# Moving the second half's output projection of an attention pipeline from step 3 to step 4

## The chip, the cores and the metric

The kernel runs on one core of a Trainium2 chip. The metric is the device time in microseconds (us) of one execution, the median of several runs. The engines are TensorE (PE in the profile, its weight loads PEld), VectorE (DVE), ScalarE (ACT), GpSimd (POOL) and SyncE (SP), which issues the DMAs.

## The reference

Two transformer blocks over 4 sequences of 1024 tokens with 128 features. The change lies in the attention of the second block:

```python
h = rms_norm(x, norm_weight)
qkv = h @ w_qkv.T                      # 16 heads of 64
q, k = apply_rope(q), apply_rope(k)
k = concatenate([persist_mem, k]); v = concatenate([persist_mem, v])   # 4 more keys
scores = q @ k.T * scale               # causal over 1024 queries
attn = softmax(scores)
out = (attn @ v) @ w_out.T
x = layernorm(x + out)
```

Ahead of it stand the first attention (16 heads of 8), a feed-forward and a SwiGLU layer, behind it a layer of 8 experts.

## The kernel before

The program runs its stages one behind the other: projection, `attention0`, `out_proj0`, `ffn0`, `swiglu`, `attention1`, `moe`. The change is in `attention1`.

**Pairs.** `attention1` takes the 16 heads of each of 4 sequences two at a time, so there are 32 pairs. `pairs` calls each engine's `body(n, p, before, ahead)` once for each pair and once more at the end. One call works on four pairs at once: for the pair `ahead` (n + 1) it projects q, k and v and applies the rotation; for the pair `n` it computes scores with queries in the partitions and takes row maxima; for the pair `before` (n - 1) it computes the scores again with keys in the partitions (scoresT), their exponentials, the product with v and the sums; and for the pair `past` (n - 2) it finishes the second half. A half, c = 0 or 1, is 512 of the 1024 queries. The half c = 1 of a pair is normalised and projected in the call after the one that computed it.

**Steps.** A call goes through steps m = 0 to 13, and each engine's program is this order written out by hand: `SCORES_AT`, `QK_AT`, `NORM_AT`, `OUT_AT` and the other tables say at which m a piece stands. An engine works strictly in its order; between engines there are only semaphores. At every step TensorE (from line 1131) issues `scores_t(before)` of this m, then the `scores` of this m, then `proj_qk`, then `proj_out(past, 1)` if m is `OUT_AT[1]`, and last `pv` of m - 2. VectorE (from line 1332) issues `add` of m - 2 (line 1330, sums exponentials in SBUF), then the row `maxima` (line 1290) of the scores of this m, then `rotate`, `normalise`, `add_out(past, 1)` (line 1312, adds the projected 512 tokens in PSUM to `x_tok`).

**The ring.** All that TensorE writes for VectorE goes through a ring `sa` of two PSUM buffers of 1024 columns: q and k projections, scores, output projections, v. `sa_use` takes the next buffer, and waits until VectorE has freed the use before the last one. So use number u waits for the end of VectorE's work on use u - 2. VectorE frees them in the same order. The uses around the change, in their order before it:

| use | step | TensorE writes | VectorE frees it by |
|---|---|---|---|
| 0, 1 | 1, 2 | `proj_qk` of q, k | `rotate`, ends with STREAM_SHUFFLE, line 1261 |
| 2 | 3 | `scores(0, 0)`, lines 1052 to 1056 | `maxima`, line 1290, three and one more for the 4 extra keys |
| 3 | 3 | `proj_out(past, 1)`, line 1127, 4 matmuls | `add_out`, line 1312 |
| 4 | 4 | `scores(0, 1)`, 512 columns | `maxima`, line 1290 |
| 5 | 4 | `scores(0, 2)`, 644 columns, and a small v product, line 1059 | `maxima` and a copy |
| 6 | 5 | `scores(0, 3)` | `maxima` |

**GpSimd** has three large operations in a call: `low_k` for each of two heads (line 1403, 64 x 1024, SBUF to SBUF), and `sine_q` for the pair ahead (line 1392, 128 x 1024, SBUF to SBUF). They follow ScalarE's copies of the rotated k (line 1182) and each other.

The pair ahead exists for the calls n = 2 to 30, the 29 calls in which every part of a call is there including `past`. In n = 31 nothing is projected ahead and `sine_q` is missing; the call behind it has neither scores nor projections.

Of the kernel before, what the change touches and what calls it, by code (L numbers as in the profile page):

```python
# [789 lines left out]
def attention1(nc, d, k, hT, x_tok):  # L790
# [44 lines left out]
    QK_AT = {1: 0, 2: 1}  # L835
    TURN_AT, LAST_MAX_AT = (10, 13), 12

    SUMS_AT, NORM_AT, OUT_AT = 7, (9, 1), (11, 3)
    STACKS_AT = {0: [(0, 0)], 1: [(0, 1)], 2: [(1, 1), (0, 2)], 3: [(1, 0)], 4: [(1, 2)], 5: [(0, 3)], 6: [(1, 3)]}
    STACK_NO = {piece: k + 1 for k, piece in enumerate(x for m in sorted(STACKS_AT) for x in STACKS_AT[m])}  # L840

# [874 lines left out]
def program(nc, d, out):  # L1716

    scratch_q = nc.dram_tensor("q_parts", [B * NG, HG, 3 * HD0, S], BF16, kind="Internal").ap()
    scratch_k = nc.dram_tensor("k_parts", [B * NG, HG, 5 * HD0, S], BF16, kind="Internal").ap()
    with ExitStack() as ctx:  # L1720
        tensor = lambda n, s, t=F32: ctx.enter_context(nc.sbuf_tensor(n, s, t))
        x_tok = tensor("x_tok", [P, NT, D])

        k = {"ident": tensor("ident", [P, P]), "eps": tensor("eps", [P, TC]), "mhalf": tensor("mhalf", [P, TC]),
             "vecs": tensor("row_vecs", [P, 8, D])}
        with nc.sbuf_tensor("post", [P, B * NG, S], F32) as post:
            with nc.sbuf_tensor("v_g", [P, B * NG, S // P, HG * HD0], F32) as v_g:
                project_qkv(nc, d, scratch_q, scratch_k, v_g)
                attention0(nc, d, k, x_tok, scratch_q, scratch_k, v_g, post)
            with nc.sbuf_tensor("x1b", [P, NT, D], F32) as x1b, nc.sbuf_tensor("x1T", [P, TOK], F32) as x1T:  # L1730
                out_proj0(nc, d, k, post, x_tok, x1b, x1T)
                ffn0(nc, d, k, x_tok, x1b, x1T)
        hT = tensor("hT", [P, TOK])
        swiglu(nc, d, k, x_tok, hT)
        attention1(nc, d, k, hT, x_tok)
        moe(nc, d, k, x_tok, out)
# [59 lines left out]
```

## Time and profile before

| | us |
|---|---|
| runs | 2878.0, 2877.7, 2874.68 (median 2877.7) |
| profiled execution | 2876.7 |
| its span, first to last instruction | 2874.3 |
| TensorE busy | 2566.0 (89%) |
| VectorE busy | 2144.6 (75%) |
| ScalarE busy | 1621.7 (56%) |
| GpSimd busy | 412.6 (14%) |

The profile is one execution. A row of a timeline gives the start from the beginning of the span, the duration, the engine, the line, the operation, what it writes and reads, the shape and how many instructions were merged; square brackets hold the idle time of the engine before it and what ended it. Durations of instructions that follow each other overlap a little, so the time between two starts is the better measure of what an instruction takes of its engine. The granted clock of TensorE is 1.00 at 2.4 GHz and 0.50 at 1.2 GHz.

### The profile page before, as it was taken

The numbers are of one execution on the slowest core, as the hardware profiler recorded it, in microseconds if no ns is written. First come the engines' busy times: TensorE is split into PE (matmuls) and PEld (weight loads), VectorE is DVE, ScalarE is ACT, GpSimd is POOL, SyncE is SP. The second block draws the span as 40 slices with busy tenths as digits, with TensorE's granted clock in tenths as the row PEclk, the third lists the DMA queues.
The fourth block names the chain that finished last, engine by engine and source line by source line (L and its number), as shares of the span: only waits on it lengthen the run. The fifth ranks groups of instructions, "written<-read, shape, count | busy, mean of one in ns | idle before, by whom it ended". The sixth has DMA issues, their size and how long they took to land. (4 is left out here: it accounts for less than half of the span.)

```text
span 2874.3 us, 46482 instructions
## 1 busy us (share of the span) xinstructions
PE 2566.0 (89%) x14656; PEld 1450.5 (50%) x14656; DVE 2144.6 (75%) x3564; ACT 1621.7 (56%) x2716; POOL 412.6 (14%) x544
## 2 busy tenths in 40 slices
PE   4788888888586589999999999999999969999998
PEld 2111111111553345555555555555555548888888
DVE  5999999999665699888988899888998632222232
ACT  2899999999331145555555555555555434444343
POOL 0000000000332222221222112221222000000000
PEclk7899999999897789999999999999999979999999
DMA  5411011100000100000000000000000010000000
GB/s 158 95 34 34 21 29 33 33 16 1 2 8 9 43 21 12 21 20 20 19 11 20 20 20 10 20 20 20 20 10 20 1 66 5 5 5 5 5 5 8
DMA packets 37991, 66.48 MB, mean 23 GB/s; under 512 B 4957, under 2 KB 22502, under 8 KB 37386
## 3 DMA queue, kind: packets, MB, share of 16 engines
q1 hardware_dynamic: 37898, 65.24, 8.1%
q8 instruction: 58, 0.95, 0.1%
q14 instruction: 35, 0.29, 0.0%
HBM read 37.70 MB, written 10.49 MB: 17 GB/s over the span
## 5 line engine op out<-in xcount | busy, mean ns | idle before, releaser
L357 DVE TENSOR_REDUCE s_neg_max<-s_scores 128x1 f32<-128x1024 f32 x512 | 598.3, 1215 | 37.5 <-PE s_scores L298 30.3
L382 ACT ACTIVATE s_exps<-s_scores,s_neg_max 128x1024 f32<-128x1024 f32 x512 | 568.8, 1113 | 59.2 <-DVE s_neg_max L357 55.9
L1202 ACT ACTIVATE s_exps<-s_scoresT 128x512 f32<-128x512 f32 (+3 forms) x640 | 279.5, 466 | 263.8 <-PE s_scoresT L1083 132.6
L1290 DVE TENSOR_REDUCE s_max<-s_scores 128x1 f32<-128x132 f32 (+7 forms) x512 | 369.8, 752 | 42.2 <-PE s_scores L1053 38.2
L298 PE MATMUL s_scores<-s_q_stack,s_k_stack 96*128 96x512 bf16 x1024 | 315.0, 394 | 84.9 <-ACT s_exps L382 50.2
L1330 DVE TENSOR_TENSOR s_exp_sum<-s_exp_sum,s_exps 128x1024 f32<-128x1024 f32 (+4 forms) x384 | 344.0, 896 | 14.2 <-PE s_outT L1105 7.2
L1079 PE MATMUL s_scoresT<-s_q,s_kHH 128*128 128x512 f32 (+3 forms) x768 | 329.5, 429 | 3.6 <-ACT s_exps L1202 1.6
L1583 ACT ACTIVATE s_hT<-s_ps_h,s_b 128x512 f32<-128x512 f32 x288 | 193.0, 688 | 232.7 <-PE s_ps_h L1516 231.9
L1670 DVE SCALAR_TENSOR_TENSOR s_acc<-s_ps_o,s_gates,s_acc 128x128 f32<-128x128 f32 x256 | 72.1, 345 | 308.7 <-PE s_ps_o L1529 308.7
L312 PE MATMUL s_post_acc<-s_exps,s_v_scaled 128*32 128x512 f32 x2048 | 277.3, 615 | 22.5 <-ACT post L372 21.8
L298 PEld LDWEIGHTS s_scores<-s_q_stack,s_k_stack 96*128 96x128 bf16 x1024 | 61.1, 98 | 427.7 <-ACT s_exps L382 376.9
L1529 PE MATMUL s_ps_o<-s_w,s_hT 128*128 128x128 f32 x2304 | 274.9, 276 | 0.0
L1529 PEld LDWEIGHTS s_ps_o<-s_w,s_hT 128*128 128x128 f32 x2304 | 268.5, 192 | 8.5
L1079 PEld LDWEIGHTS s_scoresT<-s_q,s_kHH 128*128 128x128 f32 x768 | 146.5, 191 | 245.5 <-issue 133.5
L1080 PE MATMUL s_scoresT<-s_q,s_kL 128*128 128x512 f32 (+3 forms) x768 | 266.7, 347 | 0.0
L1105 PE MATMUL s_outT<-s_exps,s_v 128*64 128x512 f32 (+3 forms) x1280 | 255.7, 487 | 0.0
L1052 PE MATMUL s_scores<-s_kHH,s_q 128*128 128x512 f32 (+3 forms) x768 | 235.4, 386 | 6.6 <-DVE s_max L1290 2.8
L1052 PEld LDWEIGHTS s_scores<-s_kHH,s_q 128*128 128x128 f32 x768 | 137.0, 197 | 42.6 <-DVE s_max L1290 20.3
L1403 POOL TENSOR_TENSOR s_kL<-s_qk,s_kHH 64x1024 fp32r<-64x1024 f32 x64 | 151.3, 2365 | 5.1
L1080 PEld LDWEIGHTS s_scoresT<-s_q,s_kL 128*128 128x128 f32 x768 | 146.1, 190 | 9.9 <-issue 0.2
L1026 PE MATMUL s_scores<-s_h_batch,s_w 128*128 128x512 f32 x256 | 126.9, 619 | 25.7 <-DMA s_h_batch<-hT 22.6
L1182 ACT ACTIVATE s_q<-s_qk 64x1024 fp32r<-64x1024 f32 x128 | 134.7, 1053 | 15.7 <-DVE s_qk L1276 13.3
(196 smaller groups left out, 3789.6 us busy)
## 6 DMA issues: line engine op xcount, KB each, us to landing
s_h_batch<-hT SPq DMA_DIRECT2D x32, 512.0 KB, 3.3
s_q_stack<-q_parts SPq DMA_DIRECT2D x48, 192.0 KB
s_k_stack<-k_parts SPq DMA_DIRECT2D x48, 192.0 KB
s_w<-qkv_wT SPq DMA_DIRECT2D x32, 192.0 KB, 2.4
k_parts<-s_qk_parts SPq DMA_DIRECT2D x40, 128.0 KB, 2.4
q_parts<-s_qk_parts SPq DMA_DIRECT2D x24, 128.0 KB, 2.4
s_w<-w1T SPq DMA_DIRECT2D x1, 2304.0 KB, 9.0
s_w<-w2T SPq DMA_DIRECT2D x1, 2304.0 KB
```

What stands on the lines that cost most here:

```text
L298: last = nc.tensor.matmul(ps[n % RING][:, half * CH:(half + 1) * CH], ks[p][:, h, (u % QG) * P:(u % QG + 1) * P], qs[p][:, h, half * CH:(h ...
L312: last = nc.tensor.matmul(po[32 * h:32 * h + 32, half * CH:(half + 1) * CH], vz[:, u % RING, h, :], e[:, u % RING, h, half * CH:(half + 1) ...
L357: nc.vector.tensor_reduce(nm[:, u % RING, h:h + 1], ps[n % RING][:], AX, ALU.max, negate=True).then_inc(max_ready, 1)
L382: nc.scalar.activation(e[:, u % RING, h, :], ps[n % RING][:], ACT.Exp, bias=nm[:, u % RING, h:h + 1], accum_out=den[:, u % RING, h:h + 1]) ...
L1052: last = nc.tensor.matmul(s[:, col + a:col + b], qi, kHH[p][h][:, first + a:first + b], start=True, stop=(b < keys))
L1079: nc.tensor.matmul(s[:, 0:n_q], kHH[p][h][:, keys], q1[p][h][:, at], start=True, stop=False)
L1080: last = nc.tensor.matmul(s[:, 0:n_q], kL1[p][h][:, keys], q2[p][h][:, at], start=False, stop=not diag)
L1105: last = nc.tensor.matmul(po[c][rows(h), qs], v[p][:, j, h, :], e_of[:, h, 0:n_q], start=(j == 0), stop=not tail, skip_group_check=True)
L1202: nc.scalar.activation(out[:, 0:n_q], stp[r][:, 0:n_q], ACT.Exp, scale=SCALE).then_inc(st_free, 1)
L1290: last = nc.vector.tensor_reduce(dst, src, AX, ALU.max)
L1330: nc.vector.tensor_tensor(esum[c][:, :, to], esum[c][:, :, to], e[RANK[m] % EB][:, :, of], ALU.add).then_inc(add_done, 1)
L1529: last = nc.tensor.matmul(ps_o[r][:, t, :], hT[r][:, f, tok], w2[:, e, f, :], start=(e > 0 and f == 0), stop=(f == NF - 1))
```

## The change

`OUT_AT` holds the step of the output projection of half 0 (of the pair `before`) and of half 1 (of the pair `past`). The second number becomes 4.

```diff
-    SUMS_AT, NORM_AT, OUT_AT = 7, (9, 1), (11, 3)
+    SUMS_AT, NORM_AT, OUT_AT = 7, (9, 1), (11, 4)
```

TensorE's `proj_out(past, 1)` moves from behind `scores(0, 0)` of step 3 to behind `scores(0, 2)` of step 4, and VectorE's `add_out(past, 1)` from behind the maxima of step 3 to behind the maxima of step 4. Every operation stays; the ring's order becomes q, k, (0, 0), (0, 1), (0, 2), output projection, (0, 3). ScalarE, GpSimd and SyncE issue what they did, in the same order.

## Rows read from the trace of the kernel before

**Rows 1.** The page, part 1: busy time of each engine, whole span.

```profile
PE 2566.0 (89%) x14656; PEld 1450.5 (50%) x14656; DVE 2144.6 (75%) x3564; ACT 1621.7 (56%) x2716; POOL 412.6 (14%) x544
```

**Rows 2.** Busy time by stretch: 29 pairs; one pair from TensorE's scoresT of step 5 on.

```profile
core 0: us, PE busy (x) PEld busy (x) DVE busy (x) ACT busy (x) POOL busy (x), PEclk, DMA share, GB/s
1079.00:2249.00 1170.00, 1156.94 (x6502) 670.87 (x6501) 1051.90 (x1423) 633.46 (x1104) 248.01 (x232) 1.00 0.05 18
...
1336.29:1361.14 24.85, 24.85 (x152) 14.66 (x150) 23.39 (x33) 10.44 (x20) 0.00 (x0) 1.00 0.08 29
```

**Rows 3.** Waits of TensorE over the 29 pairs: total, times, longest.

```profile
PE s_scores L1127 <- DVE s_t_sin L1261: 12.0, 29, 0.5
```

**Rows 4.** Timeline of the pair, TensorE: start us, us, engine, line.

```profile
1331.50 1.15 PE L1127 MATMUL s_scores<-s_out_w,s_oT 128*128 x8 [0.48 <-DVE s_t_sin L1261]
...
1332.58 0.87 PE L1105 MATMUL s_outT<-s_exps,s_v 128*64 128x388 f32 x4
...
1334.41 0.39 PE L1052 MATMUL s_scores<-s_kHH,s_q 128*128 128x512 f32 x1
...
1334.83 0.56 PE L1052 MATMUL s_scores<-s_kHH,s_q 128*128 128x512 f32 x2
...
1335.70 0.66 PE L1105 MATMUL s_outT<-s_exps,s_v 128*64 128x260 f32 x4
...
1336.29 0.50 PE L1079 MATMUL s_scoresT<-s_q,s_kHH 128*128 128x512 f32 x1
```

**Rows 5.** The same timeline, VectorE.

```profile
1329.98 1.32 DVE L1261 STREAM_SHUFFLE s_t_sin<-s_scores 128x1024 f32<-128x1024 f32 x1
...
1331.18 1.92 DVE L1330 TENSOR_TENSOR s_exp_sum<-s_exp_sum,s_exps 128x776 f32<-128x776 f32 x1
...
1334.03 0.15 DVE L1290 TENSOR_REDUCE s_pm_max<-s_scores 128x2 f32<-128x8 f32 x1
1334.10 0.67 DVE L1312 TENSOR_TENSOR x_tok<-x_tok,s_scores 128x512 f32 x1
...
1334.70 1.21 DVE L1330 TENSOR_TENSOR s_exp_sum<-s_exp_sum,s_exps 128x520 f32<-128x520 f32 x1
...
1335.83 1.41 DVE L1290 TENSOR_REDUCE s_max<-s_scores 128x1 f32<-128x512 f32 x2
```

**Rows 6.** The same timeline, GpSimd.

```profile
1329.90 2.37 POOL L1403 TENSOR_TENSOR s_kL<-s_qk,s_kHH 64x1024 fp32r<-64x1024 f32 x1
...
1332.44 2.92 POOL L1392 TENSOR_TENSOR s_t_sin<-s_t_sin,s_rope 128x1024 f32<-128x1024 f32 x1 [0.16 <-POOL s_kL L1403]
```

**Rows 7.** Groups by shape, VectorE, 29 pairs: the 512-wide maxima.

```profile
L1290 DVE TENSOR_REDUCE s_max<-s_scores 128x1 f32<-128x512 f32 x58 | 39.4, 680 | 0.0
```

**Rows 8.** Timeline of the last pair, which has no next pair.

```profile
2254.00 2.34 POOL L1403 TENSOR_TENSOR s_kL<-s_qk,s_kHH 64x1024 fp32r<-64x1024 f32 x1
...
2254.91 2.26 DVE L1330 TENSOR_TENSOR s_exp_sum<-s_exp_sum,s_exps 128x776 f32<-128x776 f32 x1 [1.16 <-PE s_outT L1105]
...
2261.03 0.69 DVE L1330 TENSOR_TENSOR s_exp_sum<-s_exp_sum,s_exps 128x520 f32<-128x520 f32 x1
```

**Rows 9.** Stretches where TensorE waits longer: attention0, last pairs, experts.

```profile
100.00:700.00 600.00, 521.69 (x2898) 95.26 (x2900) 566.73 (x603) 567.39 (x980) 28.94 (x121) 0.99 0.12 26
2249.00:2315.00 66.00, 62.07 (x327) 35.04 (x327) 37.50 (x52) 34.59 (x65) 6.17 (x7) 0.92 0.00 1
2365.00:2860.00 495.00, 480.14 (x3224) 433.79 (x3223) 136.05 (x564) 218.01 (x322) 15.69 (x26) 0.98 0.02 5
```

**Rows 10.** Waits of TensorE in the first of those stretches.

```profile
PE s_post_acc L312 <- ACT post L372: 21.8, 15, 1.5
```

**Rows 11.** Waits of TensorE in the second.

```profile
PE s_scoresT L1079 <- ACT s_exps L1202: 1.6, 2, 1.3
PE s_scoresT L1120 <- DVE s_exp_sum L1330: 1.4, 2, 1.1
```

**Rows 12.** Waits of TensorE in the third.

```profile
PE s_ps_t L1537 <- DVE s_x L99: 10.8, 6, 1.8
```

## The prediction

> **What bounds the kernel now.** I read the page first: TensorE is busy for 89% of the span, VectorE for 75% [rows 1]. These are averages over seven stages, so next I cut out the stretch that the edit touches. The 29 full calls of `attention1` stand between 1079 and 2249 us: 1170 us, 40.34 us a call, TensorE busy for 1156.9 of them, granted clock 1.00 [rows 2]. TensorE sets the pace there, and what it loses the kernel loses. VectorE is close behind, 1051.9 of 1170 us.
>
> The waits of TensorE in these calls are nearly one single wait: line 1127, the output projection that is moved, waits for the shuffle of `rotate`, 29 times, 12.0 us in all, 0.41 us a call [rows 3]. So at first sight the edit removes 12 us.
>
> Then I read one call as a timeline, TensorE, VectorE and GpSimd beside each other. On TensorE the projection starts at 1331.50, having stood still from 1331.02; the scoresT of step 5 start at 1336.29 [rows 4]. On VectorE the same stretch has no gap at all: the shuffle, an addition of 1.92 us, the maxima of (0, 0), `add_out`, an addition of 1.21 us, the maxima of (0, 1) and (0, 2) [rows 5]. Here VectorE is the late one, and TensorE keeps pace only because the ring's order happens to give it a buffer each time. From 1336.29 to the end of the call TensorE is busy 24.85 of 24.85 us [rows 2], so nothing lost before this point is caught up behind it.
>
> **Why VectorE is late there.** Both additions are slow. The same shape of 520 takes 0.69 us in the last call, where GpSimd does nothing beside it [rows 8], and 1.21 us here [rows 5]. The other starts at 1331.18, while GpSimd's line 1403 runs until 1329.90 + 2.37 = 1332.27, and ends at 1333.10, 0.83 us after it; the second starts at 1334.70 while line 1392 runs until 1332.44 + 2.92 = 1335.36, and ends at 1335.91, 0.55 us after it [rows 5, 6]. In the last call an addition that starts at 2254.91 lasts 2.26 us and ends 0.83 us after GpSimd's 2254.00 + 2.34 [rows 8]. So such an addition does its work only once GpSimd's operation is over. The shuffle and `add_out`, which have an operand in PSUM, take their usual 1.32 and 0.67 us under a running GpSimd operation [rows 5, 6].
>
> The Trainium skill, page "SBUF — State Buffer", section "Who interferes with whom", says the same of VectorE instructions with two SBUF inputs against GpSimd instructions that read SBUF, and that the second to start "fully blocks"; the trace agrees, 1.21 against 0.69 us. Were it a sharing of bandwidth, the sum below would be that of the third rival.
>
> This matters for the edit. Before it, `add_out` lies inside the time in which the second addition would be blocked anyway: the addition begins at 1334.70 and is done at 1335.91; begun at 1334.10 it would be done at 1335.91 too. Moving `add_out` out of that shadow frees nothing on VectorE in step 3.
>
> **The change part by part.** No instruction is added or removed, no DMA, and nothing on ScalarE, GpSimd or SyncE; moved are the 8 records of line 1127 on TensorE (1331.50 to 1332.58, 1.08 us start to start [rows 4]) and one `add_out` of 0.67 us [rows 5]. What counts is the ring. An interval from VectorE's end to TensorE's start is 0.20 us: the shuffle ends at 1331.30, the projection starts at 1331.50 [rows 4, 5].
>
> *Step 3.* TensorE is ready at 1331.02 and no longer takes a buffer, so `pv` starts then. Removed: 0.48 us here, 0.41 on the mean.
>
> *Step 4.* `pv` and the scoresT take 1334.41 - 1332.58 = 1.83 us, so (0, 1) starts at 1332.85. It now waits for the k buffer, free since 1331.30: no wait. It takes 1334.83 - 1334.41 = 0.42 us, so (0, 2) is due at 1333.27 [rows 4]. Now it must wait for the maxima of (0, 0), free at 1334.03 + 0.15 = 1334.18 [rows 5]. Nothing upstream of these maxima moves. It starts at 1334.38: **first new wait 1.11 us**. With the small v product it takes 1335.70 - 1334.83 = 0.87 us [rows 4], until 1335.25.
>
> *The projection* then needs the buffer of (0, 1). VectorE begins the second addition at 1334.10 and ends it at 1335.91, as before; the maxima of (0, 1) start at 1335.83, as before [rows 5], and take 0.68 us [rows 7], until 1336.51. The projection starts at 1336.71: **second new wait 1.46 us**. It takes 1.08 us, `pv` of step 4 takes 1336.29 - 1335.70 = 0.59 us, and the scoresT of step 5 start at 1338.38 instead of 1336.29 [rows 4]. Loss: 2.09 us a call (1.11 + 1.46 - 0.48).
>
> *Behind it.* Queued on TensorE behind the waiting projection are `pv` and the scoresT of step 5, for which ScalarE waits, and (0, 3), for which VectorE waits. VectorE has done the maxima of (0, 2) by then and gets `add_out` when the projection ends, near 1337.9; its 0.67 us fit in before (0, 3) arrives. That VectorE is now on time is worth nothing, since TensorE had no wait in the remaining 24.85 us [rows 2]. I price `add_out` at zero there; without that cover it would cost 0.6 us a call, 17 us.
>
> In the last full-size call without a pair ahead, and in the one after it, the same order meets a VectorE that is waiting for TensorE, so I take nothing for both, at most 1 us either way.
>
> Sum: 29 x 2.09 = 60.6 us.
>
> **The clock.** TensorE's clock stayed at 1.00 through all 29 calls [rows 2], in which it never stood longer than 0.5 us [rows 3]. Now it stands 1.11 and 1.46 us with 0.87 us of work between. Where it stood for that long, the clock fell at times. Taking (1 - clock) x stretch as what the half clock cost: in the first attention 0.01 x 600 = 6 us behind 15 waits of up to 1.5 us, 0.4 us a wait; in the experts 0.02 x 495 = 9.9 us behind 6 waits of 1.8 us, 1.6 us a wait; in the last calls of this same stage 0.08 x 66 = 5.3 us behind waits of 1.3 and 1.1 us, 2.6 us a wait [rows 9 to 12]. So bounds of 0.4 and 2.6 us a call, below them nothing if it holds. The two waits of a call count together as one, since they nearly touch. I take 0.9 us, between the first, whose waits are shorter than the two here together (2.57 us), and the second, whose 1.8 us is the nearest to them. 29 x 0.9 = 26 us.
>
> **Rivals.**
>
> 1. *Forecast: both waits, and the clock falls in part of the calls.* 60.6 + 26 = 87 us on the profiled 2876.7 is 2964; the median of the runs lies 1 us above that execution, so 2965. Own range 2948 to 2990. Chance 0.55.
> 2. *Both waits, the clock holds.* For it: a fall did not follow every such wait [rows 9, 10]. 2877.7 + 60.6 = 2938. Chance 0.18.
> 3. *The addition isn't held until GpSimd's end but takes its 1.21 us from wherever it starts.* Then begun 0.60 us earlier it ends 0.60 us earlier, and so does the second wait: 1.49 us a call, 43 us, 2921 with a steady clock. Against it: three additions that all end 0.55 to 0.83 us after GpSimd's operation [rows 5, 6, 8]. With smaller overlaps of the kind: chance 0.10.
> 4. *The clock falls in every call as in the last calls.* 60.6 + 29 x 2.6 = 136 us, 3014. Chance 0.06.
> 5. *Faster: the wait at line 1127 goes and VectorE keeps up.* The place is the maxima of (0, 1). The edit gains from the point at which they end before 1336.29 - 0.59 - 1.08 - 0.20 = 1334.42; the trace has 1336.51. It would take both additions running at their free speed beside GpSimd: the first would take 0.69 x 776 / 520 = 1.03 instead of 1.92 us, which leaves a first wait of 1.11 - 0.89 = 0.22 us and no second, against 0.41 now: -6 us, and -12 us with no wait at all, so 2866 to 2872. For it only that the one wait on the list goes. Chance 0.06.
> 6. *No change: what is lost in step 4 is caught up later in the call.* Against it TensorE's 24.85 of 24.85 us. 2878. Chance 0.05.
>
> **How the numbers follow.** I predict 2963 us for the median, case 1. Cases 5 and 6 (0.11) and case 4 (0.06) may be left outside; the rest spans 2921 less a few for smaller overlaps, to 2990: the range is 2912 to 2992. About 0.2%, 6 us, is what a measurement of this kernel can tell from no change: faster 0.06, same 0.05, slower 0.89.
>
> **What would show it.** In the changed profile the calls are 42.4 us long or somewhat more instead of 40.34. The wait of line 1127 for the shuffle is gone. In its place stand a wait of line 1052 for `maxima` (1.1 us, 29 times) and a wait of line 1127 for `maxima` (1.4 us, 29 times), some 74 us together. VectorE's first `add_out` starts near 1.0 us after the maxima of (0, 2), behind an idle gap; the second addition starts 0.6 us earlier and lasts 1.8 instead of 1.21 us. The granted clock between 1079 and the stage's end is below 1.00, near 0.98, with matmuls of twice the usual spacing behind the waits in part of the calls. The prediction would be wrong if the addition ended earlier than GpSimd's operation, if the second wait were short, or if TensorE's waits appeared without the call getting longer.

## The result, and the profile after

The changed kernel takes 2958.5 us (2957.25 to 2961.75, 4 runs) against 2876.3 us before (4 runs): ratio 1.0287, 95% interval 1.0270 to 1.0305. It is slower by 82 us; 2963 were predicted, within 2912 to 2992. The profiled execution took 2961.75 us, its span 2959.5.

The page's first part of the changed kernel, which answers to [rows 1]: no engine has more instructions than it had. TensorE is busy for 29 us more with the same 14656 records; where that comes from follows below.

```profile
PE 2595.4 (88%) x14656; PEld 1464.1 (49%) x14656; DVE 2166.9 (73%) x3564; ACT 1623.1 (55%) x2716; POOL 412.2 (14%) x544
```

The 29 calls now stand between 1081.9 and 2338.8 us, 1256.9 us, 88 more than the 1168.9 between the same two events before (line 1302, the copy of v, of the pairs 2 and 31, at 1079.06 and 2247.94). Busy time by stretch, columns as in [rows 2]; the second stretch is 2 us behind the waits of the call shown below:

```profile
1081.80:2338.70 1256.90, 1187.17 (x6498) 689.30 (x6496) 1071.30 (x1422) 633.93 (x1102) 247.53 (x232) 0.97 0.05 16
1359.00:1361.00 2.00, 2.00 (x7) 1.08 (x4) 1.18 (x3) 0.00 (x0) 0.00 (x0) 0.50 0.00 0
```

TensorE's idle time in the 29 calls grew from 13.0 to 69.7 us and its busy time from 1155.9 to 1187.2: of the 88 us, 57 are standing still and 31 are the same matmuls done more slowly.

The waits of TensorE in the changed kernel's calls (total, times, longest) are two, where [rows 3] has one:

```profile
PE s_scores L1127 <- DVE s_max L1290: 41.0, 29, 1.5
PE s_scores L1052 <- DVE s_pm_max L1290: 27.7, 29, 1.0
```

41.0 + 27.7 = 68.7 us, against 12.0. The timeline of one changed call, TensorE:

```profile
1351.70 0.87 PE L1105 MATMUL s_outT<-s_exps,s_v 128*64 128x388 f32 x4
...
1353.31 0.40 PE L1080 MATMUL s_scoresT<-s_q,s_kL 128*128 128x512 f32 x1
1353.54 0.40 PE L1052 MATMUL s_scores<-s_kHH,s_q 128*128 128x512 f32 x1
...
1355.01 0.56 PE L1052 MATMUL s_scores<-s_kHH,s_q 128*128 128x512 f32 x2 [1.00 <-DVE s_pm_max L1290]
...
1357.43 1.31 PE L1127 MATMUL s_scores<-s_out_w,s_oT 128*128 x8 [1.48 <-DVE s_max L1290]
...
1358.67 1.14 PE L1105 MATMUL s_outT<-s_exps,s_v 128*64 128x260 f32 x4
...
1359.73 0.79 PE L1079 MATMUL s_scoresT<-s_q,s_kHH 128*128 128x512 f32 x1
...
1360.75 0.63 PE L1079 MATMUL s_scoresT<-s_q,s_kHH 128*128 128x512 f32 x1
1361.18 0.63 PE L1080 MATMUL s_scoresT<-s_q,s_kL 128*128 128x512 f32 x1
```

The same stretch, VectorE, then GpSimd:

```profile
1351.94 1.93 DVE L1330 TENSOR_TENSOR s_exp_sum<-s_exp_sum,s_exps 128x776 f32<-128x776 f32 x1
...
1354.80 0.15 DVE L1290 TENSOR_REDUCE s_pm_max<-s_scores 128x2 f32<-128x8 f32 x1
1354.87 1.77 DVE L1330 TENSOR_TENSOR s_exp_sum<-s_exp_sum,s_exps 128x520 f32<-128x520 f32 x1
...
1356.56 1.42 DVE L1290 TENSOR_REDUCE s_max<-s_scores 128x1 f32<-128x512 f32 x2
...
1358.98 0.69 DVE L1312 TENSOR_TENSOR x_tok<-x_tok,s_scores 128x512 f32 x1 [0.82 <-PE s_scores L1127]
```

```profile
1350.66 2.38 POOL L1403 TENSOR_TENSOR s_kL<-s_qk,s_kHH 64x1024 fp32r<-64x1024 f32 x1
...
1353.21 2.87 POOL L1392 TENSOR_TENSOR s_t_sin<-s_t_sin,s_rope 128x1024 f32<-128x1024 f32 x1 [0.16 <-POOL s_kL L1403]
```

The reader is to see three things. First, the projection (line 1127) is at its new place behind (0, 2), and both have a bracket now: (0, 2) stands 1.00 us for the last maximum of (0, 0), which ends at 1354.80 + 0.15 = 1354.95, and the projection 1.48 us for the maxima of (0, 1). Second, the addition of 520 begins 0.07 us behind the maxima of (0, 0) and lasts 1.77 us in place of 1.21 [rows 5]: GpSimd's line 1392 runs until 1353.21 + 2.87 = 1356.08, and the addition ends at 1356.64, 0.56 us after it, as before (0.55). Third, `add_out` now waits for TensorE: VectorE stands idle for 0.82 us ahead of it, so it costs nothing.

And the clock: line 1080 at 1361.18 starts 0.43 us after line 1079 at 1360.75; ahead of the waits, line 1052 at 1353.54 starts 0.23 us after line 1080 at 1353.31, a matmul of the same 512 columns. The granted clock of the later stretch is 0.50. Another call of the same kernel, 44 us later, kept its clock. Its TensorE timeline:

```profile
1401.13 1.16 PE L1127 MATMUL s_scores<-s_out_w,s_oT 128*128 x8 [1.35 <-DVE s_max L1290]
1402.21 0.66 PE L1105 MATMUL s_outT<-s_exps,s_v 128*64 128x260 f32 x4
1402.80 0.50 PE L1079 MATMUL s_scoresT<-s_q,s_kHH 128*128 128x512 f32 x1
```

There the projection and `pv` take 1402.80 - 1401.13 = 1.67 us to the scoresT of step 5, in the call above 1359.73 - 1357.43 = 2.30 us.

Measured from one start of line 1302 to the next, the calls fall into two kinds: 9 of 29 take 42.2 to 42.5 us (mean 42.26) and 20 take 43.7 to 44.1 us (mean 43.83). All 29 of the kernel before take 40.25 to 40.60 (mean 40.31). So the waits cost 29 x 1.95 = 56.6 us, and the clock 20 x 1.57 = 31.4 us, together 88.0. (The calls alternate between a shorter and a longer kind, and six of the nine that kept their clock are of the shorter, so this split is good to some 2 us.)

The spans differ by 85.2: the call n = 2 starts 2.8 us later, and what lies behind the copy of v of pair 31 is 5.7 us shorter. Its waits of TensorE are the same to within 1 us in all; the granted clock is what differs. Neither number need come from the edit. In the ten traces of this case, the kernels before and after and the eight versions below, the call n = 2 starts between 1075.6 and 1085.2 us, and what lies behind that copy takes 620.0 to 629.7 us. The version of the kernel before whose only edit is GpSimd's `sine_q`, which does not occur behind that copy, takes 3.3 us more there than the kernel before. The 52.1 and the 68.8 us behind that copy, of the kernel before and then of the changed one:

```profile
2247.90:2300.00 52.10, 48.43 (x255) 28.17 (x254) 32.13 (x47) 27.47 (x50) 6.17 (x7) 0.90 0.00 1
2300.00:2368.80 68.80, 43.34 (x215) 29.37 (x216) 24.36 (x69) 24.86 (x38) 2.43 (x4) 0.75 0.18 69
```

```profile
2338.70:2390.80 52.10, 47.18 (x255) 27.07 (x254) 33.48 (x46) 27.52 (x50) 6.16 (x7) 0.93 0.01 1
2390.80:2459.60 68.80, 43.33 (x239) 30.04 (x239) 25.21 (x73) 25.46 (x38) 2.43 (x4) 0.80 0.18 70
```

The granted clock was 0.90 and 0.75 before, and is 0.93 and 0.80.

### The profile page after: what moved, and what is told of

The parts are those of the page before. It is cut to its first block and busy times, and to the rows that moved or that the text cites. A ratio compares the mean times of both kernels' runs of the same rounds, so it can differ in the third digit from the quotient of the medians.

```text
span 2959.5 us, 46482 instructions
## 1 busy us (share of the span) xinstructions
PE 2595.4 (88%) x14656; PEld 1464.1 (49%) x14656; DVE 2166.9 (73%) x3564; ACT 1623.1 (55%) x2716; POOL 412.2 (14%) x544
## 5 line engine op out<-in xcount | busy, mean ns | idle before, releaser
L1330 DVE TENSOR_TENSOR s_exp_sum<-s_exp_sum,s_exps 128x1024 f32<-128x1024 f32 (+4 forms) x384 | 363.6, 947 | 12.5 <-PE s_outT L1105 5.5
L1079 PE MATMUL s_scoresT<-s_q,s_kHH 128*128 128x512 f32 (+3 forms) x768 | 335.5, 437 | 3.8 <-ACT s_exps L1202 1.7
L1105 PE MATMUL s_outT<-s_exps,s_v 128*64 128x512 f32 (+3 forms) x1280 | 266.0, 504 | 0.0
```

The costliest lines, as they stand in the source:

```text
L1079: nc.tensor.matmul(s[:, 0:n_q], kHH[p][h][:, keys], q1[p][h][:, at], start=True, stop=False)
L1105: last = nc.tensor.matmul(po[c][rows(h), qs], v[p][:, j, h, :], e_of[:, h, 0:n_q], start=(j == 0), stop=not tail, skip_group_check=True)
L1330: nc.vector.tensor_tensor(esum[c][:, :, to], esum[c][:, :, to], e[RANK[m] % EB][:, :, of], ALU.add).then_inc(add_done, 1)
```

## The experiments

Each experiment was timed in alternation with the kernel before on the same chip; its time is compared with those runs (2876.6 us, 13 runs, for the first four; 2876.9 us, 23 runs, for the others, on another chip). The kernel before varies there from 2870.1 to 2883.6 us, so a few us between two versions are better read from the length of the 29 calls in the traces, 1168.9 us before and 1256.9 after the change. The waits shown below are those between 1085 and 2240 us, which is 27 to 29 of the 29 calls.

**The waits filled with useless work.** Two groups of matmuls whose results are overwritten stand where TensorE would wait. They are meant to keep its clock up and to move nothing else.

```diff
+            def fill(p, count):
+                wait_if(pe, st_free, str_.count() - 1)
+                for _ in range(count):
+                    nc.tensor.matmul(stp[str_.c % 2][:], kHH[p][0][:, 0:P], q1[p][0][:, 0:CH], start=True, stop=True)
...
                         for h, u in SCORES_AT.get(m, ()):
+                            if (h, u) == (0, 2) and past is not None:
+                                fill(1 - p, 4)
                             scores(n, p, h, u)
...
                     if past is not None and m == OUT_AT[1]:
+                        if n is not None:
+                            fill(1 - p, 6)
                         proj_out(past, 1)
```

> Step 4 as changed, but TensorE does useless matmuls while it would wait: 4 of 512 columns ahead of (0, 2) and 6 ahead of the projection, each some 0.22 us, so 0.9 and 1.3 us, just under the two waits of 1.0 and 1.4 us. They write a scoresT buffer that the next scoresT overwrite; all results stay. Theory (two waits on the ring, plus the clock that falls behind them): the call stays at some 42.4 us, the clock stays at 1.00 in the stage, and only the clock's part of the loss goes away, 25 to 30 us: some 2931 us. Rival (the loss beyond the two waits is something else, queueing or contention that the later position brings): the clock's part doesn't come back, and the time is 2955 us or, with the useless work added, above 2960 us.

Measured: 2933.5 us, ratio 1.0191 (1.0171 to 1.0212). Busy time by stretch, 1155 us of its calls: TensorE idle for 0.4 us, clock 1.00.

```profile
1085.00:2240.00 1155.00, 1154.58 (x6386) 678.23 (x6387) 1010.34 (x1340) 596.41 (x1038) 239.31 (x223) 1.00 0.05 17
```

All its calls take 42.2 to 42.6 us, as the 9 calls of the changed kernel that kept their clock. 25 us come back by giving TensorE useless work (29.5 in the 29 calls, 1227.4 against 1256.9 us); the rest, 57 us, is the time of the two waits. The rival is out.

**The projection one step later still.**

```diff
-    SUMS_AT, NORM_AT, OUT_AT = 7, (9, 1), (11, 4)
+    SUMS_AT, NORM_AT, OUT_AT = 7, (9, 1), (11, 5)
```

> The projection and its addition at step 5 instead of 4. Theory (two-buffer ring): (0, 2) still waits for the maxima of (0, 0), 1.0 us; (0, 3) then finds its buffer free, and the projection waits for the maxima of (0, 2) for 0.25 us only. Loss 0.87 us a call against before, 25 us, and a clock that falls rarely: 2900 us, at most 2915. Rival (a later projection is worse the later it comes, since what stands behind it is held up): 2960 us or more.

Measured: 2898.7 us, ratio 1.0068 (1.0043 to 1.0092). Its waits:

```profile
PE s_scores L1052 <- DVE s_pm_max L1290: 26.6, 28, 1.0
PE s_scores L1127 <- DVE s_v L1292: 4.3, 17, 0.3
```

Moved further, the projection costs 22 us instead of 82: it comes to a buffer that is nearly free (it waits 0.13 to 0.28 us, of which the list counts the longer ones), and the calls take 40.9 to 41.4 us, none with a fallen clock. The loss belongs to the place in the ring, not to lateness.

**GpSimd's sine multiplication cut to 8 columns**, in the changed kernel and in the one before:

```diff
-                nc.gpsimd.tensor_tensor(sh[0][:], sh[0][:], rope[:, 1, :], ALU.mult).then_inc(sin_done, 1)
+                nc.gpsimd.tensor_tensor(sh[0][:, 0:8], sh[0][:, 0:8], rope[:, 1, 0:8], ALU.mult).then_inc(sin_done, 1)
```

> Step 4 as changed, with GpSimd's sine multiplication (line 1392) cut from 1024 to 8 columns, so the rotated queries lack most of their sine factor: the outputs are not the reference's. Theory (VectorE's addition of SBUF operands stands until GpSimd's operation is over): the second addition takes 0.69 instead of 1.76 us, the wait of (0, 2) stays at 1.0 us, since line 1403 still blocks the first addition, and the wait of the projection falls from 1.4 to 0.3 us. 1.0 us a call over before, with few falls of the clock: 2905 to 2915 us. Rival (the second wait comes from the order of the ring alone): the wait stays above 1 us and the time above 2945 us.

Measured: 2899.4 us, ratio 1.0072 (1.0053 to 1.0092), 6 us below what was expected. Its 29 calls are 27.4 us longer than before, near the 29 of 1.0 us a call; but the call n = 2 starts at 1075.6 us, 3.4 us earlier than in the kernel before, which nothing here explains. Its waits, and the two additions of line 1330 by shape:

```profile
PE s_scores L1052 <- DVE s_pm_max L1290: 26.4, 28, 1.0
PE s_scores L1127 <- DVE s_max L1290: 9.3, 28, 0.4
```

```profile
L1330 DVE TENSOR_TENSOR s_exp_sum<-s_exp_sum,s_exps 128x776 f32<-128x776 f32 x57 | 80.9, 1419 | 0.0
...
L1330 DVE TENSOR_TENSOR s_exp_sum<-s_exp_sum,s_exps 128x520 f32<-128x520 f32 x57 | 39.4, 691 | 0.7
```

The addition of 520 is at its free 0.69 us on the mean, and the second wait at 0.33 us. The addition of 776 keeps its mean of 1.42 (half of these overlap line 1403, which is left as it was), and the first wait stays. That line 1403 is what holds the first buffer up is read from the timeline; no run took it away. One call in 29 has a fallen clock. Without GpSimd's operation the same order costs 23 us instead of 82.

> Step 3 as before, with the same cut of the sine multiplication, outputs not the reference's. Theory: TensorE's only wait in the call is for the shuffle ahead of that operation, so VectorE gains 0.5 us in step 4 and the kernel nothing: 2875 to 2877 us. Rival (GpSimd's operation already costs time before the change): 2865 us or less.

Measured: 2874.6 us, ratio 0.9993 (0.9976 to 1.0009), no difference that the runs can tell, and the 29 calls take 1168.6 us against 1168.9. Before the change that operation costs nothing; the wait is the old one:

```profile
PE s_scores L1127 <- DVE s_t_sin L1261: 11.9, 29, 0.5
```

**The maxima of (0, 0) ahead of the addition on VectorE**, in the changed kernel and in the one before:

```diff
-                        if m >= 2 and m != LAST_MAX_AT:
+                        if m >= 2 and m not in (3, LAST_MAX_AT):
                             add(before, m - 2, uses)
...
-                    if before is not None and m == LAST_MAX_AT:
+                    if before is not None and m in (3, LAST_MAX_AT):
                         add(before, m - 2, uses)
```

> Step 4 as changed, and on VectorE the maxima of (0, 0) stand ahead of the addition of step 3 instead of behind it; all results stay. Theory (what counts is when VectorE frees (0, 1), and that hangs on GpSimd's line 1392): the buffer of (0, 0) is free 1.7 us earlier, so the first wait goes; but the addition of step 3, now at 1332.3 on the clock of the old profile, holds GpSimd's sine multiplication up, and the second addition ends at 1336.1 instead of 1335.9. The projection starts at 1336.9 in any case: one wait of 2.7 us in place of 1.0 and 1.4, 2.2 us a call over before, and the clock falls at least as often: 2955 to 2975 us. Rival (each of the two waits costs its own time): the time falls by 29 us to 2930.

Measured: 2979.3 us, ratio 1.0350 (1.0335 to 1.0365), above the 2955 to 2975 expected. The first wait is gone and the second has nearly doubled:

```profile
PE s_scores L1127 <- DVE s_max L1290: 74.1, 27, 2.8
```

The kernel with one wait less is slower than the changed one: by 21 us in the medians, by 10.3 us in the 29 calls of the traces (1267.2 against 1256.9). 6 of these calls take 42.4 to 42.5 us (mean 42.42), 0.16 us above the 42.26 of the changed kernel, as the expected start of the projection said; the other 23 take 43.9 us and more. I had the clock's part a little low, 23 long calls in place of 20, but the 10 us alone would have stayed inside 2955 to 2975. The other 11 us lie outside the calls: part of it is the call n = 2 that starts 3.3 us later and the part behind the calls that is 5.2 us longer, of the size by which these differ between all the traces. Two waits in a row are not two costs: the last buffer to come free sets the time.

> Step 3 as before, with the same exchange of maxima and addition on VectorE; all results stay. Theory: TensorE's only wait is for the shuffle ahead of both, so 0.41 us a call stay and the time is that of before, 2876 us. Rival (VectorE being late costs time there): some 10 us less.

Measured: 2873.3 us, ratio 0.9995 (0.9986 to 1.0005), no difference that this can tell; the rival's 10 us are excluded, some 4 us are not. The old wait stays, 11.8 us. All but the first and the last of its calls are a little shorter, 40.03 and 40.17 us in turn against 40.25 and 40.33, for which no run shows the cause, and the last is longer, 41.97 against 40.60 us, with a wait of its own:

```profile
PE s_scores L1127 <- DVE s_t_sin L1261: 11.8, 29, 0.5
PE s_scores L1052 <- DVE x_tok L1312: 1.2, 1, 1.2
```

**On TensorE, `pv` ahead of the projection, at step 3**, alone and then with the exchange above:

```diff
-                    if past is not None and m == OUT_AT[1]:
-                        proj_out(past, 1)
...
                         pv(before, 1 - p, m - 2, uses)
+                    if past is not None and m == OUT_AT[1]:
+                        proj_out(past, 1)
```

> Step 3 as before, but on TensorE the projection of the past pair stands behind pv of this step instead of ahead of it; VectorE and the ring's order stay, all results stay. Theory: pv covers the wait of line 1127 for the shuffle, but (0, 1) then comes 0.45 us earlier to the buffer of (0, 0), which is free only at 1334.18, and waits 0.4 us there: 2876 us, the wait now at line 1052. Rival (the wait of line 1127 is all there is to gain): 12 us less, 2865.

Measured: 2876.8 us, ratio 0.9997 (0.9989 to 1.0006). The wait has changed its line and lost 1.6 us, of which the 29 calls show nothing (1169.0 against 1168.9 us):

```profile
PE s_scores L1052 <- DVE s_pm_max L1290: 10.4, 29, 0.4
```

The 12 us that the list of waits shows at line 1127 [rows 3] are not to be had by covering that wait: the next buffer comes free at the same time as before.

> Step 3 as before, with both: pv ahead of the projection on TensorE, maxima of (0, 0) ahead of the addition on VectorE; all results stay. Theory: the first covers the wait for the shuffle and the second frees the buffer of (0, 0) 1.7 us earlier, so neither wait is left, at most 0.05 us ahead of (0, 3): 0.36 to 0.41 us a call less, 2865 us, faster than both kernels. Rival (a further buffer comes late, that of the projection or of (0, 1)): no gain, 2876 us.

Measured: 2864.3 us (2862.3 to 2872.0, 6 runs), ratio 0.9965 (0.9951 to 0.9979): faster than both kernels, by 12.7 us in the medians against the one before, 6 to 14 by the interval, and by 9.2 us in the 29 calls. The list of waits has one left, in the last of them, and the clock falls behind it, so that this call takes 43.5 us in place of 40.6:

```profile
PE s_scores L1052 <- DVE x_tok L1312: 1.9, 1, 1.9
```

VectorE and GpSimd at its step 3 show the price that is paid out of sight:

```profile
1129.13 0.99 DVE L1330 TENSOR_TENSOR s_exp_sum<-s_exp_sum,s_exps 128x776 f32<-128x776 f32 x1
1129.24 3.13 POOL L1392 TENSOR_TENSOR s_t_sin<-s_t_sin,s_rope 128x1024 f32<-128x1024 f32 x1 [0.16 <-DVE s_pm_max L1290]
...
1130.60 2.32 DVE L1330 TENSOR_TENSOR s_exp_sum<-s_exp_sum,s_exps 128x520 f32<-128x520 f32 x1
```

The addition of 776 begins first and is fast, 0.99 us; GpSimd's line 1392 begins 0.11 us behind it and takes 3.13 us instead of 2.92 [rows 6]; the addition of 520 waits for it, 2.32 us. That lateness fits under TensorE's work in all calls but the last. The other 28 take 39.8 to 39.9 us.

## Why the prediction was right, and what was mis-sized in it

- *TensorE sets the pace and nothing is caught up later.* Right: with the clock steady, each call is longer by 1.95 us, while its waits grew by (68.7 - 12.0) / 29 = 1.96 us.
- *The first new wait*, for (0, 0): 1.11 us predicted, 0.96 on the mean (27.7 / 29), 1.00 in the call shown. *The second*, for (0, 1): 1.46 predicted, 1.41 measured (41.0 / 29), 1.48 in the call shown. The first is off because 0.06 us lay between VectorE's end and TensorE's start there (1354.95 and 1355.01), not 0.20. The second is off because I worked from one call: the calls alternate, with 0.9 and 1.35 us in one and 1.0 and 1.48 us in the next. Less the old wait the sum was 2.09 predicted and 1.95 measured: 4 us too much over 29 calls.
- *The second addition ends with GpSimd's operation wherever it begins.* Right: 1.77 us, end 0.56 us after it. With GpSimd's operation cut away the second wait falls from 1.41 to 0.33 us. Rival 3, an addition that keeps its 1.21 us, is out. The Trainium skill (page "SBUF — State Buffer", section "Who interferes with whom") calls the pair of ports that VectorE and GpSimd share an exclusive lock, and says that the order of issue decides who blocks. The words "fully blocks" that I quoted stand there beside VectorE's two-port modes; for these additions it is the rule of the lock that bears. The trace agrees with it, the order of begin included: in the fastest version the addition came first and GpSimd's operation was the longer one, 3.13 us.
- *`add_out` is hidden.* Right: VectorE stood idle for 0.82 us ahead of it.
- *The clock falls in part of the calls.* Right in kind; the size was low: 0.9 us a call assumed, 31.4 / 29 = 1.08 measured. The term was 26 us and is 31. That it came so near is in part luck: the 0.9 was picked between bounds of 0.4 and 2.6 us. This error and that of the waits nearly cancel, 87 predicted for the calls and 88 measured, which is luck too. Rival 2, a steady clock, would have been 2938, and 2933.5 was measured where the waits were filled.
- *The ends of the stage cost nothing.* Neither shown nor refuted: everything behind the 29 calls took 5.7 us less, with nearly the same waits and a higher mean clock, and what stands ahead of them 2.8 us more. Both are of the size by which the traces of this case differ there, whatever the edit. The prediction came out some 5 us above the measured time; 1.4 of these are the kernel before, 2877.7 us in the runs that it started from and 2876.3 in those of the comparison, and the rest lies outside the 29 calls, in what no run here explains.
- *Faster and no change.* Neither has anything in the runs: the wait at line 1127 that the edit seemed to remove only stood ahead of the next one, as the version with `pv` first showed.

What stays open is why the clock fell in 20 calls and not in the other 9. It isn't the length of the waits: of the calls with 0.9 and 1.35 us, 6 kept their clock and 8 did not, of those with 1.0 and 1.48 us, 3 and 12. The nine come at regular distances, every third or fourth call.

## What to carry to other kernels

Where two engines hand buffers of a short ring to each other, an entry that moves past others changes what each of them waits for; write down for every use when its buffer comes free, and look at the last one before the engine that sets the pace, not at the wait on the list. An operation of the late engine that lies inside a time in which it is blocked anyway costs nothing there, and taking it out frees nothing: the addition of 520 ended 0.55 us behind GpSimd's operation with `add_out` ahead of it, and 0.56 us without. A wait of TensorE in a stage that keeps its clock is priced with what a fall of the clock may cost: here half as much again as the two waits of 2.4 us together, and nothing or nearly so for the 1.2 us of waits in the versions with a short second wait.

## What the runs showed of the hardware that was not expected

Waits of 1.0 and 1.4 us with 0.9 us of work between brought a stretch at the 1.2 GHz clock in 20 of 29 calls, each 1.57 us longer for it; in 6 of the 20 the clock had fallen before the second wait was over. A single wait of 2.75 us brought one in 23 of 29, a single one of 1.9 us in the one call that had it, and one of 1.2 us, in the last call of the kernel before with the maxima first, none. A wait of 0.95 us with one of 0.2 or 0.33 us behind it brought one in 0 and 1 of 29. Ten matmuls a call whose result nobody reads, put where TensorE would have stood, made the kernel 25 us faster than without them.
